# Source one-hots on ScalarE and weighted one-hots kept in DRAM, in a three-layer relational graph convolution

### What is the reference?

```python
def _rgcn_conv(x, edge_index, edge_type, W, root, bias):
    src, dst = (edge_index[0], edge_index[1])
    x_src = x[src]
    out = x @ root + bias
    for r in range(N_REL):                                   # 4
        mask = (edge_type == r).astype(x.dtype)
        s = jax.ops.segment_sum(x_src * mask[:, None], dst, num_segments=N_NODES)
        c = jax.ops.segment_sum(mask, dst, num_segments=N_NODES)
        out = out + (s / jnp.maximum(c, 1.0)[:, None]) @ W[r]
    return out
...
x = relu(conv(x, layer 0)); x = relu(conv(x, layer 1)); x = conv(x, layer 2)
return _layernorm(x_init + x)
```

### What was edited?

In layers 2 and 3 the weighted one-hots are no longer built. Layer 1 writes each group of `S` that the later layers need to DRAM, and SyncE's queue loads it, three groups ahead of its use. The source one-hots go to ScalarE in three steps: |v - p| twice with bias -p out of PSUM, then relu(1 - .) over both halves in place; layer 3 does all of them so, layer 2 those of odd number (`shared` is true for layer 2, which then keeps the even ones on VectorE). The costs in `schedule` are changed to go with it, so that the order of items may differ.

```diff
+        self.shared = [len(b) > 2 for b in self.binned]
...
-        if it[0] == "B":
-            m = len(pl.duos[it[2]])
-            return 0.23 * m, 0.47 * m, 0.3 * m
-        if it[0] == "D":
-            m = len(pl.duos[it[2]])
-            return 0.46 * m, 0.47 * m, 0.0
+        if it[0] in "BD":
+            m, half = len(pl.duos[it[2]]), pl.shared[li]
+            return (0.23 if it[0] == "B" else 0.46) * m, (0.45 if half else 0.36) * m, (0.3 if half else 0.44) * m
...
+    by_dve = lambda li, it: pl.shared[li] and it[2] % 2 == 0
...
+        kept = [g for g in range(NG) if g >= min(pl.G1[1:])]
+        s_dram = {g: nc.dram_tensor(f"s_dram{g}", [P, 4 * P], F32).ap() for g in kept}
...
# SyncE, in the walk over the items
+                def weights_out(n):
+                    g = sgroups[n][1]
+                    e.wait_ge(q["s_S"], n + 1)
+                    e.dma_start(s_dram[g].rearrange("p (i c) -> p i c", c=P), S[:, n % NS, :, 0:P]).then_inc(s_so[n % NS], 16)
+                def weights_in(n):
+                    g = sgroups[n][1]
+                    first = g - pl.G1[0]
+                    e.wait_ge(s_so[first % NS], stores[first])
+                    if n - NS in stores:
+                        e.wait_ge(s_so[n % NS], stores[n - NS])
+                    e.wait_ge(q["s_pe"], n - NS + 1)
+                    e.dma_start(S[:, n % NS, :, 0:P], s_dram[g].rearrange("p (i c) -> p i c", c=P)).then_inc(s_si[n % NS], 16)
                 for it in items:
+                    if it[0] == "S":
+                        n = sbase[li] + it[1]
+                        if n in stores:
+                            weights_out(n)
+                        if n + SHEAD in loads:
+                            weights_in(n + SHEAD)
...
# TensorE, item S
-                        e.wait_ge(q["s_S"], n + 1)
+                        if n in loads:
+                            e.wait_ge(s_si[n % NS], loads[n])
+                        else:
+                            e.wait_ge(q["s_S"], n + 1)
...
# ScalarE
+            def apart(li, it):
+                n, m = quad_no[li, it[1], it[2]], len(pl.quads[it[2]])
+                e.wait_ge(q["s_bt"], n + 1)
+                slot_free(e, n)
+                for b in range(2):
+                    last = e.activation(oT[:, n % 2, b, 0:m * P], tbank(t_of[li, it])[:, 0:m * P], ACT.Abs, bias=dumpc[:, 4 + b:5 + b])
+                last.then_inc(q["s_oz"], 1)
+                e.wait_ge(q["s_oz"], made[li, it[1], it[2]][1])
+                e.activation(oT[:, n % 2, 0:2, 0:m * P], oT[:, n % 2, 0:2, 0:m * P], ACT.Relu, bias=dumpc[:, 6:7], scale=-1.0
+                             ).then_inc(q["s_oa"], 1)
...
# ScalarE, item B, behind the copy to gs
+                        if spread:
+                            if not by_dve(*spread):
+                                apart(*spread)
+                            spread = None
...
# VectorE
-                        if n + SHEAD < NN:
+                        if n + SHEAD < sbase[1]:
                             build(n + SHEAD)
...
-                            compare(*spread)
+                            if by_dve(*spread):
+                                compare(*spread)
```

More of the change, by code:

```diff
@@ L124, in constants @@
         "c_tri": np.stack([(e[None, :] < e[:, None]), (e[:, None] < e[None, :])], 1).astype(np.float32),
-        "c_col": np.stack([N + e, NR * N + e, e, e + P], 1).astype(np.float32),
+        "c_col": np.stack([N + e, NR * N + e, e, e + P, -e, -(e + P), np.ones(P)], 1).astype(np.float32),
         "c_need": (P * np.array(pl.need, np.float32)).reshape(pl.NP, 2),
@@ L390, in rgcn_kernel @@
     t_of, lasts = {}, []
-    quad_no, duo_no = {}, {}
+    quad_no, duo_no, made = {}, {}, {}
+    nd = na = 0
+    by_dve = lambda li, it: pl.shared[li] and it[2] % 2 == 0
     for li, items in enumerate(layers):
@@ L410, in rgcn_kernel @@
                 quad_no[li, it[1], it[2]] = len(quad_no)
-                t_uses.append(("s_ot", len(quad_no)))
+                nd, na = (nd + 1, na) if by_dve(li, it) else (nd, na + 1)
+                made[li, it[1], it[2]] = ("s_ot", nd) if by_dve(li, it) else ("s_oa", na)
+                t_uses.append(made[li, it[1], it[2]])
             elif it[0] == "B":
@@ L485, in rgcn_kernel @@
         a_dram = [nc.dram_tensor(f"a_dram{w}", [P, NB * NR * P], F16).ap() for w in range(W)]
+        kept = [g for g in range(NG) if g >= min(pl.G1[1:])]
+        s_dram = {g: nc.dram_tensor(f"s_dram{g}", [P, 4 * P], F32).ap() for g in kept}
+        stores, loads = {}, {}
+        for n, (li, g) in enumerate(sgroups):
+            if li == 0 and g in s_dram:
+                stores[n] = 16 * (1 + sum(m % NS == n % NS for m in stores))
+            if li:
+                loads[n] = 16 * (1 + sum(m % NS == n % NS for m in loads))
         ident, iota = sb("ident", [P, P]), sb("iota", [P, P])
-        dumpc = sb("dumpc", [P, 4])
+        dumpc = sb("dumpc", [P, 7])
         ident16 = sb("ident16", [P, P], F16)
@@ L623, in rgcn_kernel @@
                  "s_zero s_rep s_bd s_oh s_dn s_fd s_fp s_bc s_mb s_xa s_cv tSP tPE tACT tDVE tPOOL gd gp s_xw s_n1 "
-                 "s_bt s_ot s_bg s_gv s_ok s_bdn").split()
+                 "s_bt s_ot s_oa s_oz s_bg s_gv s_ok s_bdn").split()
         q = {n: sem(n) for n in names}
@@ L629, in rgcn_kernel @@
         s_as = [sem(f"s_as{i}") for i in range(AS)]
+        s_so = [sem(f"s_so{i}") for i in range(NS)]
+        s_si = [sem(f"s_si{i}") for i in range(NS)]
         s_z = [sem(f"s_z{i}") for i in range(NZ)]
@@ L1215, in pe_pick @@
             t_free(e, u)
-            e.wait_ge(q["s_ot"], n + 1)
+            s, count = made[li, w, k // 2]
+            e.wait_ge(q[s], count)
             for j, b in enumerate(pl.duos[k]):
@@ L1257, in rgcn_kernel, with slot_free @@
         fresh = [i for i in range(2, len(layouts)) if layouts[i] != layouts[i - 1]]
+        def slot_free(e, n):
+            if n > 1:
+                last = [v for (l, w, k), v in duo_no.items() if quad_no[l, w, k // 2] == n - 2][-1]
+                e.wait_ge(q["s_bg"], last + 1)
         def scalar_engine(e):
@@ L1308, in values @@
                 last.then_inc(q["s_pv"], 1)
+            def apart(li, it):
[8 more added lines that the diff above has]
+                             ).then_inc(q["s_oa"], 1)
             values(0)
-            lb = 0
+            lb, spread = 0, None
             for li, items in enumerate(layers):
@@ L1367, in act_fast @@
                         e.activation(gs[:, n % 2, 0:2 * D * m], tbank(t_of[li, it])[:, 0:2 * D * m], ACT.Copy).then_inc(q["s_gv"], 1)
+                        if spread:
+                            if not by_dve(*spread):
+                                apart(*spread)
+                            spread = None
+                    elif it[0] == "T":
+                        spread = li, it
+                    elif it[0] == "F" and it[1] + 1 == DN and it[1] + 1 < pl.W[li]:
+                        if not by_dve(*spread):
+                            e.wait_ge(q["s_dn"], piece_no[li, ("C", it[1], NPC - 1)] + 1)
+                            apart(*spread)
+                        spread = None
                     elif it[0] == "C" and it[1] not in pl.built[li]:
@@ L1790, in compare @@
                 e.wait_ge(q["s_bt"], n + 1)
-                if n > 1:
-                    last = [v for (l, w, k), v in duo_no.items() if quad_no[l, w, k // 2] == n - 2][-1]
-                    e.wait_ge(q["s_bg"], last + 1)
+                slot_free(e, n)
                 for b in range(2):
```

### Where does the old version spend its time?

The page is one execution under the profiler, slowest core; times in us unless marked ns, Lnnn a source line. Parts: engine busy times, 40 slices in busy tenths (PEclk is TensorE's granted clock), DMA queues, the critical chain, the costliest instruction groups (busy, mean ns, idle before and its releaser), DMA issues. The chain is left out here.

```text
span 2076.2 us, 30686 instructions
## 1 busy us (share of the span) xinstructions
PE 1701.0 (82%) x9180; PEld 1262.9 (61%) x9180; DVE 1561.3 (75%) x3983; ACT 953.3 (46%) x1701; POOL 1376.3 (66%) x1379
## 2 busy tenths in 40 slices
PE   7714789989999886699889898888799888777875
PEld 4413545556566554488677676665588667666664
DVE  7988779999887663242599999985333799999997
ACT  4531245657787782588523222324778322122211
POOL 1388777777777777577777776760777775665730
PEclk9956778999999998799999999999899898998987
DMA  7412223334454554788522222223988321222211
GB/s 228 153 35 65 66 68 111 115 117 139 139 177 140 162 182 135 241 259 272 154 65 78 68 70 72 70 77 129 290 273 270 89 52 52 55 54 53 61 37 39
DMA packets 147506, 254.91 MB, mean 123 GB/s; under 512 B 31416, under 2 KB 82488, under 8 KB 147340
## 3 DMA queue, kind: packets, MB, share of 16 engines
q1 hardware_dynamic: 99692, 161.47, 22.8%
q0 software_dynamic: 43840, 89.72, 17.0%
q10 hardware_dynamic: 3808, 1.71, 0.4%
HBM read 172.66 MB, written 80.11 MB: 122 GB/s over the span
## 5 line engine op out<-in xcount | busy, mean ns | idle before, releaser
L900 POOL DMA_INDIRECT ring<-ytab,idxc x1322 | 1312.6, 993 | 612.3 <-issue 388.0
L1671 DVE TENSOR_SCALAR S<-odd_f,relc,wc 128x129 f32<-128x129 f32 x1370 | 456.5, 399 | 6.2 <-PE psGR L1082 4.2
L1170 PE MATMUL psD<-afull,xs 128*128 128x512 f32 (+1 forms) x1078 | 352.5, 455 | 34.7 <-ACT afull L1327 18.2
L1808 DVE TENSOR_SCALAR okb<-odd_h,reck 128x513 fp32r<-128x513 f16 x450 | 312.2, 738 | 5.8 <-PE psD L1237 3.7
L1327 ACT ACTIVATE afull<-aring 128x1024 fp32r<-128x1024 f16 (+1 forms) x250 | 244.1, 1032 | 51.0 <-DMA aring<-a_dram 40.2
L1170 PEld LDWEIGHTS psD<-afull,xs 128*128 128x128 f32 (+1 forms) x1078 | 211.7, 202 | 79.9 <-DVE xs L1845 19.5
L1307 ACT ACTIVATE V<-V,val 128x25 f16<-128x25 f16 (+3 forms) x384 | 116.3, 442 | 271.7 <-DVE V L1702 271.6
L1237 PE MATMUL psD<-okb,gs 128*128 128x512 f32 x700 | 212.3, 428 | 22.2 <-ACT gs L1367 11.2
L1082 PE MATMUL psRB<-S,ring 128*128 128x128 f32 (+1 forms) x1368 | 203.5, 297 | 23.0 <-DMA ring<-ytab,idxc 22.4
L1082 PE MATMUL psGR<-S,ring 128*128 128x128 f32 x1276 | 191.3, 299 | 34.8 <-DMA ring<-ytab,idxc 25.1
L1082 PEld LDWEIGHTS psRB<-S,ring 128*128 128x128 f32 (+1 forms) x1368 | 191.6, 209 | 39.1 <-issue 20.4
(11 more groups left out here) (236 smaller groups left out, 2508.8 us busy)
## 6 DMA issues: line engine op xcount, KB each, us to landing
aring<-a_dram SPq DMA_DIRECT2D x120, 512.0 KB, 4.9
ytab<-yst SPq DMA_DIRECT2D x144, 256.0 KB
a_dram<-aring SPq DMA_DIRECT2D x60, 512.0 KB, 2.9
ring<-ytab,idxc POOLq DMA_INDIRECT x1322
hrows<-yst SPq DMA_DIRECT2D x96, 64.0 KB
yst<-hrows SPq DMA_DIRECT2D x24, 256.0 KB
yst<-in_x SPq DMA_DIRECT2D x23, 256.0 KB, 3.6
out<-yst SPq DMA_DIRECT2D x11, 256.0 KB, 2.4
```

What stands on the lines that cost most here:

```text
L900: e.indirect_dma_start(rows_at(n, i, m), None, Y[li % 2], bass.IndirectOffsetOnAxis(ap=idxc[0:m, t:t + 1], axis=0)).then_inc(landed(n), 16)
L1170: last = e.matmul(bank[:], xs[0:m, s, i, :], a, start=(i == 0 and s == 0), stop=(i == NB - 1 and s == 1))
L1671: last = e.tensor_scalar(run3(S[:, n % NS, i, 0:P + 1]), odd128f, relc[:, t:t + 1], wc[:, t:t + 1], ALU.is_equal, ALU.mult)
L1808: last = e.tensor_scalar(run3(okb[:, n % 3 * 2 + j, 0:NR * P + 1]), odd512, reck[:, at:at + 1], None, ALU.is_equal)
```

### How long did it take before?

| quantity | value |
|---|---|
| time, median of 3 runs (range) | 2081.58 us (2080.82 to 2083.4) |
| the profiled execution: its own time / span of its trace | 2077.97 us / 2076.2 us |
| busy, whole span: TensorE / VectorE / ScalarE / GpSimd | 1701.0 / 1561.3 / 953.3 / 1376.3 us |
| the gathers (L900), 1322 of them | 993 ns busy each, and 388.0 us of issue in all |
| ScalarE, PSUM to SBUF copy of 128x512 (L1367) | 579 ns |
| ScalarE, 128x1024 from SBUF (L1390) | 1041 ns |
| loads of the dense matrices, `aring<-a_dram` | 120, 512 KB each, 4.9 us to landing |

### What did the forecast say?

VectorE bounded the bucket windows of layers 2 and 3, TensorE layer 3's dense stretch, with the gather's pace next. The sum 45 + 12 + 20 - 12 = 65 us gave about 2016 us, 8 times in 10 between 1975 and 2066.

### What happened to the run time?

New time over old: 0.9337, so faster.

| | median | runs |
|---|---|---|
| before | 2081.11 us | 8 (2078.51 to 2083.4) |
| after | 1943.21 us | 8 (1941.04 to 1944.26) |

The ratio is 0.9337 (95% interval 0.9326 to 0.9347): about 138 us, or 6.6%, faster. The profiled execution of the changed kernel took 1944.49 us, with a span of 1942.7 us.

What follows compares the result with a forecast made beforehand.

Steps and rivals of the forecast that it cites:

- The mechanism: Bucket windows of layers 2 and 3: VectorE is nearest limit, TensorE waits for its one-hots, gather engine stands still 58 us.
- 45 us: Layer 3's gathers: most of the 58 us that the gather engine waits for TensorE would be saved, say 45 us.
- 12 of the 76 us behind the last gather: Layer 3's end, where VectorE is 60.26 us busy: 12 us of the 76 us there would be saved.
- 20 us for layer 2 and its end: Layer 2, already closer to the gather's pace: 20 us saved in it and at its end.
- 12 us for the loads: The two dense stretches: 256 KB loads, about 52 GB/s, fill the DMA engines and cost 12 us together.
- The way to a slower kernel: SyncE's ordered queue lands weights late, TensorE waits, dense stretches grow by a fifth: about 2110 us; chance of slower 0.12.
- ScalarE's share: Source one-hots on ScalarE: about 2.2 us a quad, some 140 us in layer 3, for which it has room.

### Why was the prediction right in direction and fell short by half?

The prediction was 2016 us (1975 to 2066); the measured time is 1943.2 us, a gain of 138 us where 65 were forecast.

- **The mechanism held, and it is the main cause.** VectorE was the limit in the bucket windows and held TensorE back, which waited 54.7 us of 300 for source one-hots there. With the weighted one-hots stored and loaded and the source one-hots on ScalarE, TensorE keeps up with the gathers. A run of both offloads in the old order of items shows it: the gather engine's waits for TensorE in layer 3 went from 58.4 to 1.2 us, layer 3's 398 gathers ran at 1.25 us each, and the kernel took 1934.0 us against 2082.1 us. The order of items alone, without the offloads, gave 7.6 us (2074.5 us).
- **The step that failed: the sum took the gather engine's waits, 58 us in layer 3, as the measure of how late TensorE was, and left out the ring's backlog.** It added 45 us of these waits, 12 us behind the last gather and 20 us for layer 2 and its end, and took off 12 us for the loads: 65 us. By the spans of the profiled executions these places gave 20.6, 56.8 and 53.7 us. The waits are only what the ring could not hold. Nine groups of gathered rows stood in it when the last gather was issued, and TensorE went on with them for 46 us in layer 3 and 34 us in layer 2; in the changed kernel for 3.4 and 6.6 us. The kernel before with five ring slots instead of nine shows that waits and backlog are one quantity: in layer 3 there were 24.0 us more of waits and 23.7 us less behind the last gather, in layer 2 the gathers took 21.7 us longer and the pause behind them was 23.9 us shorter, and the whole took 1.0016 of the time.
- **"12 of the 76 us behind the last gather" was 57 us.** The prediction gave no working for this term beside VectorE's 60.26 busy us there. For 46 of the 72.3 us that the trace has behind the last gather, TensorE was still working off the backlog and the bucket products mixed with it. Measured: 72.3 to 15.5 us (to 30.0 us in the old order).
- **"20 us for layer 2 and its end" was 54 us.** Layer 2's gathers shortened by 22.9 us, close to their 23.8 us of waits, and the pause for layer 3's table by another 30.8 us (52.2 to 21.4): again the backlog, which went from 34 to 6.6 us.
- **"45 us" for layer 3's gathers was 21 us here and 51 us in the old order.** The relief was there, and the edited costs took part of it back: they place all bucket work of layer 3 ahead of its last 16 groups, so that the gathers wait 38 us for TensorE. In the old order both offloads took 1934.0 us, 9 us less than the change with its edited costs.
- **"12 us" for the loads was not found.** The DMA engines did fill, as foreseen (0.94 busy and 296 GB/s in the dense stretch). But both offloads in the old order took the same time without stores and loads as with them, 0.9294 against 0.9289 of the kernel before. Three dense windows of layer 3 were 1.7 us shorter without them (91.9 against 93.6 us), and the last gather came no earlier (1902.0 against 1901.5 us), as the gathers' own 1.25 us set that layer. In the new order, where the gathers do wait for TensorE, it was not tried, so a cost there stays open. The way to a slower kernel, weights that land late, was not met: no row of TensorE's waits names a loaded weight.
- **ScalarE's share was sized about right:** two steps of 0.684 us and one of 1.150 us make 2.5 us for a full set of one-hots by the median durations, where 2.2 were estimated.

The two parts are largely substitutes. On top of the new order (2074.5 us) the stored S alone gave 1965.1 us, the source one-hots on ScalarE alone 1978.5 us, and both 1943.2 us: 109 and 96 us apart, 131 us together. Either one alone left VectorE nearly full (268 and 266 us of 300 in the bucket windows) and still gave most of the gain. By layer it matters which work leaves the engine: from layer 2's first gather to layer 3's the stored S alone saved 48 us and ScalarE alone 25 us (both 46), behind that 59 and 73 us (both 81). With both in the old order what remains is the gather's pace. TensorE's own work also became cheaper with the relief, 1701.0 to 1645.7 us, at a higher granted clock; no run sets the share of that apart.

### What carries over to other kernels?

When a producer runs ahead into a ring, its waits understate how late the consumer is: add the backlog, which is the time from the producer's last item to the consumer's last use of one, at the end of every stage that is waited for. Size an offload by how far the consumer can catch up to the next limit, here items times the producer's own pace, and not by the waits that the trace names. And when work is taken off an engine, try the old order of items before tuning its costs: here the retuned costs moved waits about and lost 9 us.

### What did the runs show of the hardware?

TensorE's granted clock rose with the relief, and its work became cheaper. In 1600 to 1900 us, before and then after:

```profile
1600.00:1900.00 300.00, 241.49 (x1453) 206.12 (x1452) 263.88 (x580) 72.03 (x116) 201.20 (x214) 0.91 0.24 66
```

```profile
1600.00:1900.00 300.00, 272.50 (x1827) 226.92 (x1825) 203.93 (x410) 210.88 (x347) 204.78 (x217) 0.99 0.38 103
```

At a granted clock of 0.91, in a stretch with waits for one-hots of up to 4.0 us, the engine spent part of the time at 1.2 GHz; at 0.99, with waits of up to 1.9 us, it ran at 2.4 GHz nearly throughout. The same 9180 matmuls were busy for 1645.7 us instead of 1701.0, and the mean duration of a matmul that sums with the key one-hots (`okb`) fell from 428 to 401 ns. The Trainium skill, page "TensorE: Matmul & The Clock Gate", section "Part 1: The HAM clock gate (the "warmup" mystery)", says that the chip sets this clock by how busy the engine has been of late; the two rows agree.

An activation whose bias is a column in SBUF took longer here than a copy of the same size, by medians of the changed kernel: |v - p| on 128x512 took 684 ns, the copy out of the same banks to `gs` 597 ns; relu(1 - .) on 128x1024 took 1150 ns, the copy `aring<-afull` of that size 1057 ns. The differences are 87 and 93 ns. The function changed along with the operand, so no run here sets the operand's part apart. The Trainium skill, page "ScalarE: Activation LUTs", section "What ACT_TABLE_LOAD costs", gives about 93 ns for each such operand, and these differences agree.

The gathers were not slowed by 303 GB/s of traffic, their own included: at 0.96 DMA share (1400 to 1544 us of the changed kernel) GpSimd issued 115 of them in 144 us, still 1.25 us each.
